# A transformer layer on one core: constant rows by DMA and another order in the prologue

**Trace summary.** One profiled execution on the slowest core, in us unless ns is written; L12 is line 12 of the kernel. 1 busy time (PEld: TensorE's weight loads), 2 busy tenths in 40 slices (PEclk: granted clock), 3 DMA queues, 4 the chain that ended last, 5 costly groups with the idle time before them and its releaser, 6 DMA issues. The chain is left out here.

```text
span 1387.8 us, 36495 instructions
## 1 busy us (share of the span) xinstructions
PE 1185.0 (85%) x14724; PEld 675.6 (49%) x14724; DVE 742.3 (53%) x1320; ACT 560.0 (40%) x916; POOL 352.8 (25%) x236
## 2 busy tenths in 40 slices
PE   2187976898889889898899988898898988998898
PEld 1124731673357533674347633575336733575454
DVE  7894568337834377245853378343862467402422
ACT  1103620653246432563336532464325622364443
POOL 5800500222224022151223222240220512200433
PEclk9999985899989999999999999999998999999999
DMA  5320221122002210022101220022100221000000
GB/s 161 91 74 25 68 72 51 27 65 80 30 19 67 46 70 9 20 67 67 56 2 34 71 77 26 19 67 48 67 10 19 68 78 45 10 3 9 1 9 8
DMA packets 51561, 63.61 MB, mean 46 GB/s; under 512 B 17200, under 2 KB 46768, under 8 KB 47152
## 3 DMA queue, kind: packets, MB, share of 16 engines
q1 hardware_dynamic: 51392, 61.16, 14.7%
HBM read 42.14 MB, written 19.01 MB: 44 GB/s over the span
## 5 line engine op out<-in xcount | busy, mean ns | idle before, releaser
L543 ACT ACTIVATE probs<-ps 128x512 f32<-128x512 f32 x512 | 294.1, 598 | 240.2 <-PE ps L1070 211.7
L779 DVE TENSOR_REDUCE col_max<-ps 128x2 bf16<-128x1024 f32 x256 | 308.8, 1227 | 119.4 <-PE ps L1042 117.8
L459 POOL TENSOR_TENSOR probs<-probs,spread 128x512 f32<-128x512 f32 x128 | 164.1, 1282 | 645.8 <-DVE probs L794 531.5
L1070 PE MATMUL ps<-qrel,rel 128*128 128x32 bf16 x5120 | 210.5, 194 | 0.0
L1070 PEld LDWEIGHTS ps<-qrel,rel 128*128 128x128 bf16 x5120 | 181.6, 102 | 0.0
L559 ACT ACTIVATE probs<-ps 128x512 f32<-128x512 f32 x136 | 81.3, 598 | 211.4 <-PE ps L1120 211.3
L1063 PE MATMUL ps<-qst,kst 128*128 128x64 bf16 x2560 | 137.0, 200 | 33.9 <-issue 17.7
L1086 PE MATMUL ps<-probs,v_ones 128*32 128x256 f32 x2048 | 158.6, 390 | 2.5 <-ACT probs L543 1.5
L1033 PE MATMUL ps<-k_pc,content_op 64*128 64x512 bf16 x512 | 115.7, 445 | 49.6 <-DVE col_max L779 46.5
L1063 PEld LDWEIGHTS ps<-qst,kst 128*128 128x128 bf16 x2560 | 104.3, 102 | 94.2 <-issue 78.1
L1153 PE MATMUL ps<-probs,wd 128*128 128x512 f32 x272 | 148.9, 639 | 0.0
(11 more groups left out here) (166 smaller groups left out, 1329.3 us busy)
## 6 DMA issues: line engine op xcount, KB each, us to landing
qst<-q_pieces SPq DMA_DIRECT2D x96, 64.0 KB
qrel<-q_pieces SPq DMA_DIRECT2D x32, 192.0 KB
qrel<-q_pieces SPq DMA_DIRECT2D x32, 128.0 KB
q_pieces<-q_pc SPq DMA_DIRECT2D x8, 384.0 KB, 3.0
k_pieces<-k_pc SPq DMA_DIRECT2D x8, 384.0 KB, 2.5
q_pieces<-q_even SPq DMA_DIRECT2D x8, 384.0 KB, 3.6
q_pieces<-q_odd SPq DMA_DIRECT2D x8, 384.0 KB, 4.2
k_pieces<-far_pc SPq DMA_DIRECT2D x8, 384.0 KB, 4.9
```

The costliest lines, as they stand in the source:

```text
L459: pool.tensor_tensor(inner[:, n % NINNER, :], gated[:, n % NGATED, :], spread[:, n % NSPREAD, :], ALU.mult).then_inc(inner_done, 1)
L543: act.activation(probs[:, u % 2, :, q0:q0 + QG], bank[n % NT].rearrange("p (h q) -> p h q", q=QG), ACT.Exp, scale=SCORE_SCALE).then_inc(ex ...
L779: dve.tensor_reduce(col_max[:, :, u], ps[:, pair:pair + 2, :], AX_X, ALU.max).then_inc(group_maxima, 1)
L1070: last = pe.matmul(by_query[:, :, j:j + 2], rel[:, t0:t0 + P], qrel[:, :, q0:q0 + 2], start=False, stop=(j == QG - 2), skip_group_check=True)
```

**Old kernel.**

| | us |
|---|---|
| median of 3 runs (lowest, highest) | 1387.42 (1384.71, 1393.13) |
| profiled execution: its time / its span | 1389.6 / 1387.8 |
| PE / DVE / ACT / POOL busy in the span | 1185.0 / 742.3 / 560.0 / 352.8 |
| first matmul of `turn_h` (L977) starts | 26.38 |
| first matmul of `lead_scores` (L1033) starts | 67.33 |
| first matmul of `full_scores` (L1063) starts | 118.83 |
| the last table load (`sel`), issue to landing | 3.6 |
| DMA rate from 12.00 to 26.20 us (first loads, experts) | 260 GB/s |
| DMA rate from 66.40 to 110.30 us (loads of the stacks) | 70 GB/s |

**Task.**

```python
mod = (silu(c) @ wmod).reshape(B, 6, 1, -1)            # sa, ca, ga, sb, cb, gb
h = layernorm(x) * (1 + ca) + sa
q, k, v = proj(Wq, bq), proj(Wk, bk), proj(Wv, bv)     # of h, by head
scores = (einsum('bhqd,bhkd->bhqk', q, k) + einsum('bhqd,qkd->bhqk', q, rel_emb[dist])) / sqrt(8)
local = softmax(scores) @ v
sigma = elu(q) + 1
linear = (sigma @ M) / (sigma . z + 1e-6)
x = x + ga * ((gate * local + (1 - gate) * linear) @ Wo.T + bo)
h = layernorm(x) * (1 + cb) + sb
x = x + gb * experts(h)                                # 8 of 32 experts, and a shared one
```

**Modification.** Rows of the stacks that hold constants are filled by twelve DMAs from two new inputs of zeros and ones, in place of five memsets of whole stacks: `kst`, `kst_far` and `qst` on POOL and `qrel` on DVE (`q_even` and `q_odd` stay on POOL). The fills are issued after the table loads, and the expert loads move behind the load of `lead`. On DVE the modulation moves behind the first variance, and the copies of `rel_lead` and `sel` and `cut_table()` move from the end of the prologue to before the first split.

```diff
+        unused = [slice(SLOT * s + MROW, SLOT * (s + 1)) for s in range(2)]
+        fills = []
+        for s, rows in enumerate(unused):
+            own_slot = slice(SLOT * s, SLOT * (s + 1))
+            fills += [(qst[own_slot, 1 - s].rearrange("p a q -> p (a q)").bitcast(F32), a["zeros"]),
+                      (qst[rows, s].rearrange("p a q -> p (a q)").bitcast(F32), a["zeros"][0:SLOT - MROW])]
+            fills += [(qrel[rows, HP * t:HP * (t + 1), :].rearrange("p h q -> p (h q)").bitcast(F32),
+                       a["zeros"][0:SLOT - MROW]) for t in range(2)]
+            fills += [(dst[rows].rearrange("p a q -> p (a q)").bitcast(F32), a["ones"]) for dst in (kst, kst_far)]
...
                 sp.dma_start(lead[:].rearrange("p a j -> p (a j)"),
                              lead_dram.rearrange("i (r a) j -> r i (a j)", a=HP)).then_inc(lead_in, 16)
+                if first:
+                    load(expert_loads, experts_in)
...
             load(table_loads, tables_in)
-            load(expert_loads, experts_in)
-            store_pieces(0)
-
-            sp.wait_ge(pool_set, POOL_SETS)
-            sp.wait_ge(vec_set, VEC_SETS)
+            load(fills, fills_in)
+            store_pieces(0, first=True)
+
+            sp.wait_ge(fills_in, 16 * len(fills))
+            sp.nop(nofuse=True)
             load_stacks(0)
...
             first_norm(0)
-            pool.memset(kst[:], 1.0).then_inc(pool_set, 1)
-            pool.memset(kst_far[:], 1.0).then_inc(pool_set, 1)
-            pool.memset(qst[:], 0.0).then_inc(pool_set, 1)
             pool.wait_ge(pool_set, POOL_SETS)
...
-            scales, gates = mod_all[:, 1:5:3, :], mod_all[:, 2:6:3, :]
-            dve.wait_ge(mod_mm, 1)
...
+            def modulation():
+                scales, gates = mod_all[:, 1:5:3, :], mod_all[:, 2:6:3, :]
+                dve.wait_ge(mod_mm, 1)
...
                 variance(link, x_pre, var_done)
+                if first:
+                    modulation()
                 dve.wait_ge(rstd_done, b + 1)
...
                 normalise(x_pre, x_pre, h_done)
                 if first:
-                    dve.memset(qrel[:], 0.0).then_inc(vec_set, 1)
                     dve.wait_ge(first_in, 16 * len(first_loads))
...
                     dve.wait_ge(masks_ready, 3)
+                    dve.wait_ge(tables_in, 16 * len(table_loads))
+                    dve.tensor_copy(rel_lead[:], rel_lead32).then_inc(rel_lead_ready, 1)
+                    dve.tensor_copy(sel[:], sel32[:]).then_inc(consts_ready, 1)
+                    dve.wait_ge(rel_lead_ready, 1)
+                    cut_table()
...
             prepare(0, first=True)
-            dve.wait_ge(tables_in, 16 * len(table_loads))
-            dve.tensor_copy(rel_lead[:], rel_lead32).then_inc(rel_lead_ready, 1)
-            dve.tensor_copy(sel[:], sel32[:]).then_inc(consts_ready, 1)
             hand_over(0)
             for u in range(NL):
                 lead_maxima(0, u)
             negate_maxima(0)
-            cut_table()
             prepare(1)
```

More of the change, by code:

```diff
@@ L209, in build @@
         first_in, tables_in, experts_in = sem("first_in"), sem("tables_in"), sem("experts_in")
+        fills_in = sem("fills_in")
         pool_set, vec_set, masks_ready, rel_lead_ready = (
@@ L293, in build @@
         VALUES = (1, 3, 5, 7)
-        POOL_SETS, VEC_SETS = 6, 4
+        POOL_SETS, VEC_SETS = 3, 3
         block = ctx.enter_context(nc.Block())
@@ L312, in load_for_output, with store_pieces @@
                 sp.dma_start(x_res, a["x"][bass.ds(b, 1)].rearrange("o (n p) d -> p (o n) d", p=P)).then_inc(res_in, 16)
-            def store_pieces(b):
+            def store_pieces(b, first=False):
                 sp.wait_ge(stacks_in, ONE + 16 * N_STACK * b)
@@ L646, in const_link @@
                 dve.wait_ge(consts_chain, consts)
-            scales, gates = mod_all[:, 1:5:3, :], mod_all[:, 2:6:3, :]
-            dve.wait_ge(mod_mm, 1)
[L651 to L657, removed]
+            def modulation():
+                scales, gates = mod_all[:, 1:5:3, :], mod_all[:, 2:6:3, :]
+                dve.wait_ge(mod_mm, 1)
+                const_link(dve.tensor_copy(mod_all[:, 0:6, :], ps[:, 0, 0:6 * B].rearrange("p (m b) -> p m b", b=B)))
+                const_link(dve.tensor_scalar(scales, scales, 1.0, None, ALU.add))
+                const_link(dve.tensor_scalar(mod_mag[:], gates, -1.0, 0.25, ALU.mult, ALU.max))
+                const_link(dve.tensor_tensor(mod_mag[:], mod_mag[:], gates, ALU.max))
+                const_link(dve.tensor_scalar(gates, gates, 0.0, 2.0, ALU.is_ge, ALU.mult))
+                const_link(dve.scalar_tensor_tensor(gates, gates, 1.0, mod_mag[:], ALU.subtract, ALU.mult))
+                const_link(dve.tensor_scalar(mod_all[:, 6, :], mod_all[:, 2, :], bo[:], None, ALU.mult))
             def cut_table():
@@ L1321, in _layouts @@
         "wu": inner_weights(v["L0_ffn_w_up"], v["L0_ffn_sh_up"]),
+        "zeros": np.zeros((SLOT, HP * S // 2), f),
+        "ones": np.full((SLOT - MROW, HP * S // 2), 0x3F803F80, np.uint32).view(f),
         "wd": np.ascontiguousarray(down), "sel": np.tile(np.eye(E, dtype=f), (3, 1)),
```

**After the run.** Faster: a run takes 0.65% less time than it did.

The changed kernel takes 1378.31 us (median of 12 runs, 1373.86 to 1382.67) against 1386.96 us (12 runs, 1382.26 to 1393.13) for the kernel before: 8.65 us less, ratio 0.9935, 95% interval 0.9914 to 0.9956. The forecast was 1377 us.

A forecast was written before the change was run, and what follows sets the result against it. The prediction took the serial prologue to be bound by a chain of waits, with no full engine. Gains of 8.1, 0.9 and 1.1 us sum to 10.1, so 1387.4 - 10.1 = 1377.3; predicted 1377 us, range 1371 to 1383.

The forecast's parts named there:

- Normalising and q: Serial prologue on DVE: without POOL's memsets, normalising ends near 10.6 us instead of 26.2, and q is there near 15.6.
- The cutting ahead of the split: Before the first split: tables near 14.4, copies 0.9, cutting 7.8; split near 23.2 instead of 31.3, 8.1 us gained, not 15.6.
- What follows keeps its order, so that I carry these 8.1 us on: From the first split to attention: the order of work is unchanged, so the 8.1 us gained at the split carry on.
- some 2 us either way: DVE's linear branch: POOL's subtractions slow it at another place, worth some 2 us either way.
- the expert loads only against POOL's `rel_op`: Expert load, now after the lead load: it must land before POOL is through with rel_op; no size given.
- There the maxima's own chain takes over: End of prologue: with the cutting gone (ended 118.7), the maxima's load issued at 115.06 lands near 117.6; 1.1 us gained.
- 0.9 for two copies taken off behind it: Between linear branch and hand-over: the copies of rel_lead and sel leave the path, 0.9 us gained.
- 1.1 for the cutting taken off the end: Behind the maxima: the cutting, which ended last at 118.7, leaves the path, 1.1 us gained.
- The slower side: 2.3 MB of fills at 70 GB/s take 33 us, delaying lead's store and rel_op: about 1393 us; slower by over 1%, 0.03.

**Why the prediction was right, and which step of it was not.**

**The main cause.** The kernel is faster because POOL's memsets of whole stacks no longer hold up DVE at the head of a serial prologue. With the memsets put back in place of the fills, and the new order kept, normalising ends at 24.05 us instead of 10.56, the first split of q into pieces starts at 37.05 instead of 22.65, attention at 124.10 instead of 109.43, and the kernel takes 1394.07 us against 1378.31, a ratio of 1.0042 (interval 1.0019 to 1.0066) to the kernel before. The fills are worth 14.7 us at the start of attention; the new order without them costs 5.3; the trace's gain is their difference, 9.4 us, and the measured one 8.65.

**Normalising and q.** The forecast was that normalising ends near 10.6 and q is there near 15.6 us. They came at 10.56 and 15.52. What the trace of the kernel before showed was right: the four instructions ended with POOL's last memset and took 13.96 us, and without it 1.11. The Trainium skill, "SBUF — State Buffer" (Who interferes with whom), has the rule: GpSimd and a VectorE copy or tensor_scalar in its two-port fast modes exclude each other for a whole instruction. The traces agree that one blocks the other: with the memsets put back a tensor_scalar over 128x16 took 7.02 us, and in the kernel before, with POOL idle, 0.17. Those 7.02 us lasted through two memsets of 3.51 us, one behind the other, and not only through one.

**The cutting ahead of the split.** The forecast was that the tables land near 14.4, and that cutting takes back half of the head start, so that the split starts near 23.2 (its terms, 14.4, 0.9 and 7.8, make 23.1): 8.1 us gained and not 15.6. It started at 22.65, 8.7 us sooner. But the argument that those other 7 us were lost to the cutting does not hold for the start of attention: with the cutting put back behind the maxima the split started at 15.62, the maxima were ready 13.9 us sooner, and attention started only 1.3 us sooner; the kernel took 1379.03 us against 1378.31. With the DMAs in this order, the place of the cutting hardly matters.

**"What follows keeps its order, so that I carry these 8.1 us on".** The forecast took it that all work behind the first split comes 8.1 us sooner. This step failed. Two chains run from the split to attention, DVE's (linear branch, maxima) and the DMAs' (pieces stored to DRAM and loaded back into the stacks), and they moved by different amounts. DVE's maxima came 10.8 us sooner, of which 9.1 stood at the end of the linear branch (66.41 to 57.27) and the rest came from the copies of `rel_lead` and `sel` and a wait for PE of 0.86 that went. (The forecast left some 2 us either way for POOL's subtractions of the expert weights. Sigma took 1.78 us instead of 4.65, the two divisor steps 4.48 and 2.23 instead of 2.57 and 0.24: 1.0 us more in all, against 1.6 us less for the first cast of the far keys.) The loads of the stacks came only 7.5 us sooner, since the expert loads, now ahead of the stores of `q_even`, `q_odd` and the far keys, kept those from landing: `q_even` took 11.2 us instead of 3.1, the far keys' store 5.3 instead of 2.5. The forecast weighed the expert loads only against POOL's `rel_op`, and nothing was put down for these stores. With the stores of the two copies issued ahead of the expert loads, the stacks started 2.4 us sooner and attention 1.7.

**"There the maxima's own chain takes over".** The forecast was that, with the cutting gone from the end, attention starts when the maxima's load, issued at 115.06, has landed, near 117.6; the loads of the stacks were no term of it. This is the step that named the wrong bound. It is the loads of the stacks that set the start of attention: they take some 57 us from first issue to last byte, and the store of the maxima was not done until they were, on SP's queue or on ACT's. Already in the kernel before, SP waited 3.2 us for that store while the last stacks came in; the forecast took the load's issue at 115.06 as the end of the maxima's own work. With the maxima ready 13.9 us sooner, the cutting being back at its old place, SP waited 17.9 us for it. In the five traces that have the new place of the expert loads and these loads unaltered (the changed kernel; memsets back; cutting back; copies' stores first; trip on ACT's queue), attention started 60.2 to 61.7 us after the first of them, with the maxima's store issued anywhere from 86.33 to 115.20. What the end of the cutting had cost on top of that was some 1.9 us (attention started 62.8 us after the first load of the stacks before, 60.9 after, in one execution of each), where 1.1 was forecast.

**Why the sum came out.** The forecast's sum ran along DVE's chain: 8.1 us at the split, 0.9 for two copies taken off behind it, 1.1 for the cutting taken off the end, 10.1 in all. The path that binds gave 7.5 at the stacks and 1.9 for the cutting, 9.4. Both follow from the same split, and the errors (1.5 us too much, 0.8 too little) are of opposite sign: the stall of DVE and its size were foreseen, but that the sum came this near is in part luck.

**The slower side.** The forecast's way to lose was that the fills run at the 70 GB/s of the stacks and hold up `lead`. They were issued from 11.22 to 17.27 and the last landed near 28.8, 2.36 MB in 17.5 us or about 135 GB/s; the store of `q_lead` behind them took 5.8 us instead of 2.3. `lead` was issued right behind k's store all the same, at 32.70, and `rel_op` waited 0.58 us for it. That was near the edge: where the cutting stood at its old place and q was split 7 us sooner, SP waited 6.1 us for `q_lead`'s store behind the fills before it could issue `lead`, and in the execution with the maxima's trip on ACT's queue 1.5 us. The expert loads, issued behind `lead`, were to land before POOL ends `rel_op`; they landed near 45.2, `rel_op` ended at 44.96, and POOL stood idle for 2.3 us.

**Open.** What limits the loads of the stacks was not settled: cut into single piece rows, with 8 DMA engines at work instead of 2 or 3, they moved 59 to 71 GB/s in mid-load instead of 52 to 62, and ended later, but each then went into 8 partitions instead of up to 24. Why the maxima's store is done only when the loads are was not shown either. The modulation under the variance was not tried alone; DVE's idle 3.35 us ahead of the tables in the changed kernel says that it brought nothing there.

**What to carry to other kernels.**

Before carrying a shift down one engine's chain, list every chain that meets at the end of the stretch (here DVE's maxima and the DMA's stacks), and carry the shift down each; the chain that then ends last counts. A short DMA that takes 4 us in a trace may be waiting there for a long one: see what the DMAs move while it is out, and do not take its time as fixed. Constants that are needed late should not be set by POOL beside DVE's first work: the memsets held DVE for some 14 us, where DMAs from a constant input cost 0.5 us of issue each. But these DMAs hold up what is issued behind them while they last (here until near 28.8 us).

**What was not expected of the hardware.**

The loads of the stacks, each into 8 to 24 partitions, moved 52 to 84 GB/s at a DMA share of 0.13 to 0.39, and cut into pieces of 8 partitions 57 to 71 GB/s at about 0.5, taking 64 us from first issue to last byte instead of 57: more engines and fewer partitions to a load, and no gain. A small store to DRAM issued on ACT's queue, which held nothing else, took 12.9 us until the load behind it could be issued, while loads of SP's queue were under way; it was done as they ended.
